# Reordering three engine queues in the attention phase of a gated cross-attention and mixture-of-experts kernel

## What was changed

In ScalarE's queue the copy of the turned rows' high half moves from behind the copy of the values to just ahead of the fourth turned group. In VectorE's queue the low half of the turned rows of tile t - 4, which stood behind the second maximum, becomes that of tile t - 3 at the end of the step before, between the third and the fourth turned group; the first two maxima move ahead of the division by the sums; the residual sum (`x2`) moves from behind the third maximum to behind the division, and its statistics move ahead of the fourth maximum. In TensorE's queue the fourth transposes move ahead of the projections for q.

```diff
 ScalarE:
                 if live(t, NB):
                     expo(t, par, 3)
                     turned(t, 2)
+                b = t - 3
+                if live(b, NB):
+                    act.wait_ge(xnt_mm, b + 1)
+                    wait(act, xnt_stored[o], 16 * half(b, o))
+                    wait(act, lr_mm, b - 1)
+                    act.activation(xnt[o][:, 0], xnt_ps, ACT.Copy).then_inc(xnt_hi, 1)
+                if live(t, NB):
                     turned(t, 3)
                 b = t + 1
...
-                b = t - 3
-                if live(b, NB):
-                    act.wait_ge(xnt_mm, b + 1)
-                    wait(act, xnt_stored[o], 16 * half(b, o))
-                    wait(act, lr_mm, b - 1)
-                    act.activation(xnt[o][:, 0], xnt_ps, ACT.Copy).then_inc(xnt_hi, 1)
 VectorE:
+                if live(t, NB):
+                    maxima(t, par, 0)
+                    maxima(t, par, 1)
                 b = t - 1
                 if live(b, NB):
                     dve.wait_ge(av_mm, GRP * b + GRP)
...
-                if live(t, NB):
-                    maxima(t, par, 0)
-                    maxima(t, par, 1)
-                b = t - 4
-                if live(b, NB):
-                    dve.wait_ge(xnt_hi, b + 1)
-                    dve.tensor_tensor(xnt[par][:, 1], xnt_ps, xnt[par][:, 0], ALU.subtract).then_inc(xnt_ready, 1)
+                b = t - 2
+                if live(b, NB):
+                    dve.wait_ge(oproj_mm, b + 1)
+                    dve.wait_ge(res_loaded[par], 16 * half(b, par) + 16)
+                    wait(dve, x2_stored[par], 16 * half(b, par))
+                    wait(dve, xn2_ready, b - 1)
+                    dve.scalar_tensor_tensor(out=x2[par][:], in0=o_ps, scalar=v["tgate"][:, 0:1], in1=xr[par][:],
+                                             op0=ALU.mult, op1=ALU.add).then_inc(x2_ready, 1)
...
                     maxima(t, par, 2)
                 b = t - 2
                 if live(b, NB):
-                    dve.wait_ge(oproj_mm, b + 1)
-                    dve.wait_ge(res_loaded[par], 16 * half(b, par) + 16)
-                    wait(dve, x2_stored[par], 16 * half(b, par))
-                    wait(dve, xn2_ready, b - 1)
-                    dve.scalar_tensor_tensor(out=x2[par][:], in0=o_ps, scalar=v["tgate"][:, 0:1], in1=xr[par][:],
-                                             op0=ALU.mult, op1=ALU.add).then_inc(x2_ready, 1)
-                if live(t, NB):
-                    maxima(t, par, 3)
-                b = t - 2
-                if live(b, NB):
                     dve.wait_ge(x2_ready, b + 1)
                     dve.bn_stats(st2[par][:], x2[par][:]).then_inc(ln2_self, 1)
+                if live(t, NB):
+                    maxima(t, par, 3)
+                if live(b, NB):
+                    wait_apart(dve, spare, ln2_self, b + 1)
+                    dve.bn_aggr(mv2[par][:], st2[par][:]).then_inc(ln2_stats, 1)
...
-                b = t - 2
-                if live(b, NB):
-                    wait_apart(dve, spare, ln2_self, b + 1)
-                    dve.bn_aggr(mv2[par][:], st2[par][:]).then_inc(ln2_stats, 1)
...
                     turned(t, 2)
+                b = t - 3
+                if live(b, NB):
+                    dve.wait_ge(xnt_hi, b + 1)
+                    dve.tensor_tensor(xnt[o][:, 1], xnt_ps, xnt[o][:, 0], ALU.subtract).then_inc(xnt_ready, 1)
+                if live(t, NB):
                     turned(t, 3)
 TensorE:
                     attend(t, 1, par)
+                if live(t, NB):
+                    turn(t, 3)
                 b = t + 2
                 if live(b, NB):
                     pe.wait_ge(acts_ready, b + 1)
                     project(b, par, 0, WQ)
                 if live(t, NB):
-                    turn(t, 3)
                     attend(t, 2, par)
```

## The program it belongs to

```python
# x, ctx: 32 x 128 x 256 float32; 16 heads of 16; 8 experts of width 1024, 2 of them for each row
x = x + tanh(g_xattn) * attention(layernorm(x), ctx, ctx)     # q from x, k and v from ctx, biases
x = x + tanh(g_ffn) * moe(layernorm(x))
def moe(x):                                                   # rows of 256
    probs = softmax(x @ Wg); vals, idx = top_k(probs, 2); weights = vals / (sum(vals) + 1e-9)
    out = sum over the two experts of weight * (silu(x @ W1[e] + b1[e]) @ W2[e] + b2[e])
    return out + 0.1 * (silu(x @ Ws1 + bs1) @ Ws2 + bs2)
```

## Baseline

| what | value |
|---|---|
| median of 3 runs (lowest to highest) | 1177.53 us (1175.18 to 1179.88) |
| profiled execution: time, span, mean granted clock | 1188.14 us, 1186.3 us, 0.889 |
| busy over the span: PE, DVE, ACT, POOL | 948.0, 613.6, 635.8, 362.2 us |
| first and last scores of the attention phase | 28.8 us, 428.8 us |
| 350 to 430 us: PE, DVE, ACT busy; granted clock | 61.57, 65.40, 58.99 us of 80; 0.96 |
| 480 to 1130 us: PE, DVE, ACT busy; granted clock | 557.42, 221.83, 295.57 us of 650; 0.93 |

### One profiled run, no edit

The page is one execution under the profiler, slowest core; times in us unless marked ns, Lnnn a source line. Parts: engine busy times, 40 slices in busy tenths (PEclk is TensorE's granted clock), DMA queues, the critical chain, the costliest instruction groups (busy, mean ns, idle before and its releaser), DMA issues.

```text
span 1186.3 us, 29529 instructions
## 1 busy us (share of the span) xinstructions
PE 948.0 (80%) x10046; PEld 827.9 (70%) x10047; DVE 613.6 (52%) x1084; ACT 635.8 (54%) x1442; POOL 362.2 (31%) x437
## 2 busy tenths in 40 slices
PE   3777787877887765544466999999999999999775
PEld 2666676766776654533355989998999899888664
DVE  3878887788778864533132333233323323333564
ACT  2877777777677753322242545555554555555331
POOL 5132233322232311677202311111111111104675
PEclk9888878777789976877777999999999999999898
DMA  2222323222121113443242211111111111203665
GB/s 93 73 94 92 110 97 102 88 88 90 59 77 57 59 46 106 105 63 63 23 132 91 60 54 44 50 47 53 44 46 51 46 52 44 55 28 112 195 186 157
DMA packets 82886, 92.98 MB, mean 78 GB/s; under 512 B 18617, under 2 KB 70978, under 8 KB 82818
## 3 DMA queue, kind: packets, MB, share of 16 engines
q1 hardware_dynamic: 72162, 72.31, 21.0%
q0 software_dynamic: 8864, 18.66, 6.0%
q10 hardware_dynamic: 1792, 1.09, 0.3%
HBM read 62.88 MB, written 29.14 MB: 78 GB/s over the span
## 4 chain that ended last, share of the span: by engine, by line
PE 39%; DMA 9%; DVE 4%; issue 4%; POOL 3%; SPq 2%; ACT 1%; DVEq 0%; POOLq 0%
PE ps L90 12%; PE ps L91 12%; PE ps L92 12%; DMA b_sb<-in_w 4%; POOL yg L955 3%; PE ps L1223 1%; DMA x_dram<-og 1%; DMA xg<-xnt_dram 1%; DMA yg<-ydisp,pos_all 1%; DVE og L1101 1%; DMA og<-x_dram 1%; DVE w_l L1128 1%; ACT a_h L990 0%; DVE a_l L1124 0%; DMA out<-og 0%
## 5 line engine op out<-in xcount | busy, mean ns | idle before, releaser
L980 ACT ACTIVATE a<-ps,b_sb 128x256 f32<-128x256 f32 x312 | 130.5, 470 | 174.7 <-PE ps L92 174.7
L1124 DVE TENSOR_TENSOR a_l<-a,a_h 128x2048 f16<-128x2048 f32 x55 | 126.1, 2292 | 152.7 <-ACT a_h L990 142.5
L944 POOL DMA_INDIRECT xb<-xrow,tokg x78 | 77.0, 987 | 381.3 <-PE ps L1223 162.9
L90 PE MATMUL ps<-xbt_h,w_h 128*128 128x256 f16 x624 | 170.1, 273 | 1.6 <-DVE xbt_l L1177 1.6
L91 PE MATMUL ps<-w_l,a_h 128*128 x624 | 170.1, 273 | 0.0
L91 PE MATMUL ps<-xbt_l,w_h 128*128 128x256 f16 x624 | 170.1, 273 | 0.0
L90 PE MATMUL ps<-w_h,a_h 128*128 x624 | 170.1, 273 | 0.0
L92 PE MATMUL ps<-w_h,a_l 128*128 x624 | 170.1, 273 | 0.0
L92 PE MATMUL ps<-xbt_h,w_l 128*128 128x256 f16 x624 | 170.1, 273 | 0.0
L400 ACT ACTIVATE w_h<-ps,mx 128x128 f32<-128x128 f32 x512 | 143.0, 386 | 30.8 <-DVE mx L480 30.8
L90 PE MATMUL ps<-xg,ws_h 128*128 128x256 f16 x256 | 76.2, 298 | 86.2 <-DMA xg<-xnt_dram 84.3
(11 more groups left out here) (204 smaller groups left out, 2587.0 us busy)
## 6 DMA issues: line engine op xcount, KB each, us to landing
ydisp<-og SPq DMA_DIRECT2D x39, 256.0 KB, 2.1
stage<-in_w SPq DMA_DIRECT2D x16, 512.0 KB, 3.7
b_sb<-in_w SPq DMA_DIRECT2D x16, 512.0 KB, 7.4
og<-x_dram SPq DMA_DIRECT2D x48, 128.0 KB, 3.5
xs<-in_x SPq DMA_DIRECT2D x32, 128.0 KB, 2.1
cs<-in_ctx SPq DMA_DIRECT2D x32, 128.0 KB, 2.2
xr<-in_x SPq DMA_DIRECT2D x32, 128.0 KB, 2.1
x_dram<-x SPq DMA_DIRECT2D x32, 128.0 KB, 1.7
```

Of the source, the lines that this page charges most:

```text
L90: eng.matmul(out, stationary[0], moving[0], start=start, stop=False)
L980: ins = act.activation(a32[:, f * R:(f + 1) * R], h_ps(f), ACT.Silu, scale=1 / WSCALE, bias=b1_sb[:, bass.ds(own_e * FB + f, 1)] if is_exp ...
L1124: dve.tensor_tensor(a[par][1][:], a32[:], a[par][0][:], ALU.subtract).then_inc(a_ready, 1)
```

## Expected

The prediction took VectorE as the new limit, busy 11.2 of each 13.67 us step. Gains of 36 us (20 steps with weight loading) and 17 us (12 without), 53 us in all, gave 1124 us, range 1100 to 1152.

## On the chip

The edit saved 4.8% of the run time.

The changed kernel takes 1122.31 us (median of 4 runs, 1116.49 to 1126.51) against 1178.35 us before on the same chip: a ratio of 0.9524, interval 0.9472 to 0.9577. The experiments ran on a chip on which the kernel before took 1190.85 us beside the first four of them and 1191.58 us beside the other two, so they are compared by their ratio to before; "us" behind a ratio is that ratio taken of 1178.35 us.

The account below looks back on a forecast made before the run.

Parts of the forecast that it names:

- the first mechanism: Attention phase: TensorE waits 2.2 us for VectorE's low half, 60.3 us over 28 waits; making it a step earlier removes this.
- the terms of the sum: Attention steps: 20 with weight loading give 36 us, 12 without at about 1.4 us give 17 us, 53 us in all.
- Near the 60.3 us of the wait: Attention phase: the summed gain of 53 us was held to lie near TensorE's total wait for the low half.
- The fourth transposes: TensorE's queue: they no longer stand behind the projections for q, about 0.7 us of TensorE.
- The maxima, 0.6 us earlier: VectorE's queue: the two maxima begin about 0.6 us earlier, in place of the normalisation, and the first exponentials with them.
- VectorE reaches its first turned group only 0.4 to 0.5 us earlier: Attention step: the group, at 258.63 before, gains only this, since all but the half stays ahead of it on VectorE.
- VectorE is the new limit, a step can lose 2.5 us at most: Attention step: VectorE is busy 11.2 of 13.67 us, capping the gain at 2.5 us a step, 77 us over 31 steps.
- The way to a slower end: Fourth transposes make TensorE wait for the last exponentials; projections come 0.6 us later each step: about 1195 us; slower 0.04.

## Review

### Why the prediction was right in time, and what it left out

The forecast was 1124 us and the measured time is 1122.31 us. The direction and the first mechanism held: TensorE stood 2.2 us in each step for the low half of the turned rows, which VectorE reached late, and after the change it does not stand there. But the sum came out by luck: its terms were mis-sized in opposite directions, and a cause was missing from it.

**The main cause, measured.** The change saves 55.8 us in the attention phase. 33.7 us is the order of the queues: with TensorE's clock held up by products that nobody reads, the phase takes 374.0 us in the old order and 340.3 us in the new. The other 22.1 us is the clock: in the old order the granted clock fell to 0.50 while TensorE stood, and the transposes and projections behind ran at 1.2 GHz until 260.7 us of a step that began at 251.91. Holding it up without any change of order took 25.8 us off that phase, and the kernel to 0.9821 of its time. (By the ratios of the timed runs the two parts are 38 and 18 us.) The new order leaves shorter stands (at most 1.12 us in the step looked at), and three steps in four run at a granted clock of 1.00, which is 2.4 GHz. The Trainium skill's page "TensorE: Matmul & The Clock Gate" (Part 1, "What's actually happening") has it that the throttled state is the default and activity releases it. The trace agrees: 1.00 while the scores ran, 0.51 in the second microsecond without work, and 1.00 again at 260.7 us, after TensorE had worked from 255.2 us on.

**The step that failed: the terms of the sum.** The prediction put 20 steps with weight loading at 1.7 to 1.9 us, 36 us in all, and 12 without (there are 11) at 1.4 us, 17 us, all from the order. Measured from the starts of the scores, the 20 steps in which VectorE ran a split, the third to the twenty-second, gave 47.2 us (269.1 to 221.9), and the other 11 gave 8.5 us (130.7 to 122.1). At one and the same clock the order is worth 12.42 - 10.9 = 1.5 us in a step with loading and 11.74 - 10.9 = 0.85 us in one without. Both of the prediction's prices for the order were too high, and the clock, which it put at nothing without a reason although the window that it read showed 0.76, made up for it. Rows that would have told it were there: two steps of the kernel before with the same work on VectorE took 13.32 us at a clock of 0.74 and 11.74 us at 1.00.

**"Near the 60.3 us of the wait."** The wait was removed, but its length is not what the time fell by. With only the two halves of the turned rows formed earlier, the wait was gone and the kernel took 0.9846 of its time, 18 us less: TensorE now stood 1.62 us for the first exponentials and 0.96 us for the residual sum, both late by VectorE's order, and so almost as long.

**The fourth transposes.** The prediction named 0.7 us of TensorE for them, which in 31 steps is 22 us. That was about right: moved alone they took the kernel to 0.9764 of its time (28 us, interval 22 to 33, with the clock of the phase up from 0.84 to 0.88), and without them the changed kernel loses 22 us. ScalarE waited 65.9 us of the phase for the transposes of the exponentials before and 6.1 us after; with the transposes alone moved it waited 37.9 us and with the halves alone 32.9, so it takes both. The gains do not add up either: the halves alone gave 18 us, the transposes alone 28, and both together 37.

**The maxima, 0.6 us earlier.** This fits, but was not shown alone: with VectorE's old order the step is 11.46 us in place of 10.89 at the full clock. That run put the residual sum back as well, for which TensorE then stood 0.96 us. The old order also costs the clock in every second step with weight loading, and in all it is worth 19 us.

**"VectorE reaches its first turned group only 0.4 to 0.5 us earlier."** It was 0.86 us: 258.63 - 251.91 = 6.72 us into the step before, and 254.85 - 248.99 = 5.86 us after.

**"VectorE is the new limit, a step can lose 2.5 us at most."** Not so, though close in the steps with weight loading. The step of 13.67 us became one of 10.89, 2.8 us less. VectorE's busy time was no fixed sum: the same 25 instructions took 11.05 us in the step of before and 10.60 in the one after. The durations of their records add up to 12.3 and 12.2 us, and after the change they overlap more. With 10.60 of 10.89 us VectorE is nearly full there, but the steps without loading have it busy for about 9.5 of 10.9 us, standing up to 1.3 us for the scores, and are no shorter. So VectorE's load does not end the step in these; that it is the chain from scores over maxima, exponentials, transposes and products back to TensorE's next scores is argued from the waits and was not tested.

**The way to a slower end**, fourth transposes that keep TensorE waiting for the last exponentials, did not occur: in the step looked at the exponentials end at 257.05 us and the transposes begin at 257.16, right behind other products.

### What to carry to other kernels

When TensorE stands in a loop, read the granted clock of single steps beside the wait. The price of the stand is its own length, where it lies on the chain, and what the work behind it loses at the lower clock. Steps of the same kernel at both clocks give that price with no experiment if they run the same work: here 13.32 and 11.74 us, while a step of 13.69 us that still held one weight split would have set the price too high. Filling the stand with products that nobody reads separates the two and is cheap to try (here it took the kernel to 0.9821 of its time by itself). The Trainium skill's page "TensorE: Matmul & The Clock Gate" ("Loop structure matters more than you think") puts it on the loop nest whether the matmuls stay fast. Here it was the order of another engine's queue: the reordered kernel's clock over the phase is 0.95 where it was 0.84. And before a wait is priced, ask what would release the engine next: here removing the longest wait alone gave 18 us, and moving one group of transposes 28.

### What the runs showed of the hardware

Where TensorE stood 2.1 to 2.5 us for the low half in the kernel before, the granted clock of the step was below 1.00 each time (0.75 to 0.88). A stand of 1.70 us went either way: in one step of the kernel before the clock fell to 0.50 within the stand (0.74 over the step), in another it stayed at 1.00. Two shorter stands close together, 1.62 and 0.96 us, went with a fall in three of four steps with weight loading, and stands of 1.12 and 0.59 us in one of four. What decides it was not measured. Products of 1.92 us put into each stand held the clock at 1.00 in every step.
